# Moving short attention's turned probabilities from TensorE to DMAs and VectorE

### What is the reference?

```python
def _attention(q, k, v, bias):
    scores = jnp.einsum('bhqd,bhkd->bhqk', q, k) / jnp.sqrt(jnp.float32(hd))
    if bias is not None:
        scores = scores + bias[None, None]
    attn = jax.nn.softmax(scores, axis=-1)
    return jnp.einsum('bhqk,bhkd->bhqd', attn, v)

# x (16, 512, 256), 16 heads of 16
decay_bias = -jnp.abs(pos[None, :] - pos[:, None]) * (1.0 - decay_factor)
out_short = _attention(q, k_s, v_s, decay_bias)
out_long = _attention(q, k_l, v_l, None)
out = alpha * out_short + (1.0 - alpha) * out_long      # heads joined, then @ Wo
x = layernorm(x + out @ Wo)

def step(c, xt):                                        # over the 16 batches
    ft = sigmoid(xt @ wf.T + c @ uf.T + bf)
    it = sigmoid(xt @ wi.T + c @ ui.T + bi)
    gt = tanh(xt @ wc.T + c @ uc.T + bc)
    return ft * c + it * gt
h = tanh(x @ wo.T + c_final @ uo.T + bo)
x = layernorm(x + h)
```

### Which lines change?

In 25 short quarters (5, 7, ..., 53) the probabilities are not turned on TensorE. ScalarE and GpSimd write them in an order in which each block of 32 keys lies apart; 16 DMAs a quarter, issued by SyncE, move blocks of 32 partitions to other partition groups (SBUF to SBUF, 2 KB a row, 1 MB a quarter); VectorE turns 32 x 32 blocks, one instruction for a tile, two loops later (tiles 0 and 1) and three loops later (tiles 2 and 3). Such a quarter is weighed three loops after its scores and not one. The output sums of long and short attention have PSUM places of their own and are added by VectorE, half a batch at a time. To make room, the rings of keys and turned tiles are shorter and the queries are loaded and projected in five parts instead of three. Of the quarter ahead of a moved one, all four turned tiles are copied by ScalarE. The tasks of SECOND follow FIRST directly in a moved quarter.

```diff
-Q_PARTS = [(0, 2), (2, 9), (9, 16)]
+Q_PARTS = [(0, 2), (2, 4), (4, 8), (8, 12), (12, 16)]
...
-K_RING, P_RING, T_RING = 3, 6, 8
+K_RING, P_RING, T_RING = 2, 6, 4
+
+MOVED = range(5, 54, 2)
...
+BY_PE = [n for n in range(QUARTERS) if n not in MOVED]
+PE_TURNED = {4 * n + j: 4 * i + j for i, n in enumerate(BY_PE) for j in range(4)}
+WEIGHED_IN = {n: n + (3 if n in MOVED else 1) for n in range(QUARTERS)}
+WEIGHED = sorted(range(QUARTERS), key=lambda n: (WEIGHED_IN[n], n))
+WEIGHED_AT = {n: i for i, n in enumerate(WEIGHED)}
+
+HALVES = [n for n in WEIGHED if n % 2]
+TAKEN_AT = {n: i for i, n in enumerate(HALVES)}
...
+        apart_of = lambda n: apart[MOVED.index(n) % 2]
+        turned_of = lambda n, j: turned_moved[:, j] if n in MOVED else turned[:, j]
+        turned_by_act = lambda u: u % 2 == 0 or u // 4 + 1 in MOVED
+
+        BLOCKS_IN = 16 * 16
+
+        def slot_free(eng, u):
+
+            was = u - P_RING
+            if was in PE_TURNED:
+                eng.wait_ge(turn_full, PE_TURNED[was] + 1)
+            elif was >= 0:
+                eng.wait_ge(exp_done, was + 1)
...
+            def move(n):
+
+                sp.wait_ge(normed, 4 * (n + 1))
+                if n != MOVED[0]:
+                    sp.wait_ge(block_turned, 4 * MOVED.index(n))
+                for a in range(4):
+                    for r in range(4):
+                        sp.dma_start(blocks[32 * r:32 * r + 32, a, :, :, :], apart_of(n)[32 * a:32 * a + 32, r, :, :, :]).then_inc(blocks_in, 16)
...
+            for n in MOVED:
+                if n > 5 and n % 4 == 1:
+                    load_x(n // 4 + 2)
+                if n in (13, 29):
+                    load_queries(3 if n == 13 else 4)
+                move(n)
...
-                pool.tensor_scalar(probs[:, u % P_RING, :], probs[:, u % P_RING, :], inverse[:, u % 8:u % 8 + 1], share,
-                                   ALU.mult, ALU.mult).then_inc(normed, 1)
+                at = apart_of(n)[:, :, u % 4, :, :].rearrange("p r c j -> p r (c j)") if n in MOVED else probs[:, u % P_RING, :]
+                pool.tensor_scalar(at, at, inverse[:, u % 8:u % 8 + 1], share, ALU.mult, ALU.mult).then_inc(normed, 1)
...
+                dst = probs[:, u % P_RING, :]
+                if n in MOVED:
+                    src = src.rearrange("p (c r j) -> p c r j", c=TC, r=4)
+                    dst = apart_of(n)[:, :, u % 4, :, :].rearrange("p r c j -> p c r j")
+                    if MOVED.index(n) >= 2:
+                        act.wait_ge(blocks_in, BLOCKS_IN * (MOVED.index(n) - 1))
+                act.activation(dst, src, ACT.Exp, bias=least[:, u % 8:u % 8 + 1], scale=-1.0,
                                accum_out=total[:, u % 8:u % 8 + 1]).then_inc(exp_done, 1)
...
-            def take_outputs(b):
-
-                dve.wait_ge(weighed, 4 * (b + 1))
-                if b:
+            def take_outputs(n):
+
+                b, half, at = n // 4, half_of(n), TAKEN_AT[n]
+                dve.wait_ge(weighed, WEIGHED_AT[n] + 1)
+                if b and half == 0:
                     dve.wait_ge(ot_done, b)
-                dve.tensor_scalar(own[:, :, :], out_ps[:, b % 2, :, 0, :], mask[:, 0:1], None, ALU.mult).then_inc(out_step, 1)
-                dve.wait_ge(out_step, b + 1)
-                dve.scalar_tensor_tensor(ot[:, :, :], out_ps[:, b % 2, :, 1, :], mask[:, 1:2], own[:, :, :], ALU.mult, ALU.add).then_inc(out_taken, 1)
+                if at:
+                    dve.wait_ge(out_taken, at)
+                dve.tensor_copy(both[:, :, :], out_ps[:, half, 0, :, :]).then_inc(out_step, 1)
+                dve.wait_ge(out_step, 3 * at + 1)
+                dve.tensor_tensor(both[:, :, :], out_ps[:, half, 1, :, :], both[:, :, :], ALU.add).then_inc(out_step, 1)
+                dve.wait_ge(out_step, 3 * at + 2)
+                dve.tensor_scalar(own[:, :], both[:, 0, :], mask[:, 0:1], None, ALU.mult).then_inc(out_step, 1)
+                dve.wait_ge(out_step, 3 * at + 3)
+                dve.scalar_tensor_tensor(ot[:, half, :], both[:, 1, :], mask[:, 1:2], own[:, :], ALU.mult, ALU.add).then_inc(out_taken, 1)
+
+            def turn_blocks(n, j):
+
+                i = MOVED.index(n)
+                dve.wait_ge(blocks_in, BLOCKS_IN * (i + 1))
+                if i:
+                    dve.wait_ge(weighed, WEIGHED_AT[MOVED[i - 1]] + 1)
+                src = blocks[:, :, j, :, :].rearrange("p a c j -> p c a j")
+                dve.transpose(turned_moved[:, j, :, :].rearrange("p c (a i) -> p c a i", a=4), src).then_inc(block_turned, 1)
...
+                if n - 3 in MOVED:
+                    turn_blocks(n - 3, 2)
+                    turn_blocks(n - 3, 3)
                 if n < QUARTERS:
                     find_least(4 * n)
                     find_least(4 * n + 1)
-                if 1 <= n <= QUARTERS:
+                if n - 1 in BY_PE and not turned_by_act(4 * n - 1):
                     turn_out(4 * n - 1)
...
+                for done in HALVES:
+                    if n == WEIGHED_IN[done]:
+                        take_outputs(done)
+                if n - 2 in MOVED:
+                    turn_blocks(n - 2, 0)
+                    turn_blocks(n - 2, 1)
...
+                if n in MOVED:
+                    pe.wait_ge(block_turned, 4 * MOVED.index(n) + 4)
+                else:
+                    for j in range(PAIRS):
+                        emptied_after(pe, ("turn", 4 * n + j))
...
-                        last = pe.matmul(out_ps[rows, b % 2, half, :, :].rearrange("p h q -> p (h q)"), vals[b % 2][:, c, att, cols],
-                                         turned[:, (4 * n + j) % T_RING, c, :], start=(att == 0 and c == 0), stop=(att == 1 and c == TC - 1))
+                        last = pe.matmul(out_ps[rows, half, att, :, :].rearrange("p h q -> p (h q)"), vals[b % 2][:, c, att, cols],
+                                         turned_of(n, j)[:, c, :], start=c == 0, stop=c == TC - 1)
...
-                if 1 <= n <= QUARTERS:
+                if n - 1 in BY_PE:
                     turn(4 * n - 2)
                     turn(4 * n - 1)
                 for task in FIRST[n]:
                     work_on(task)
-                if 1 <= n <= QUARTERS:
-                    weigh(n - 1)
-                if n < QUARTERS:
+                if n in MOVED:
+                    for task in SECOND[n]:
+                        work_on(task)
+                for done in WEIGHED:
+                    if n == WEIGHED_IN[done]:
+                        weigh(done)
+                if n in BY_PE:
                     turn(4 * n)
                     turn(4 * n + 1)
-                for task in SECOND[n]:
+                for task in SECOND[n] if n not in MOVED else ():
```

More of the change, by code:

```diff
@@ L26 @@
 BIG = 3.0e38
-Q_PARTS = [(0, 2), (2, 9), (9, 16)]
+Q_PARTS = [(0, 2), (2, 4), (4, 8), (8, 12), (12, 16)]
+Q_RING = 8
+PART_IN = {4: 1, 10: 2, 26: 3, 42: 4}
 WARM_UPS = 16
@@ L54, in plan @@
     second[0] = [("v", (0, 2)), ("v", (0, 3))]
-    second[4] += [("q", (1, 0)), ("q", (1, 1))]
-    second[22] += [("q", (2, 0)), ("q", (2, 1))]
+    for n, part in PART_IN.items():
+        second[n] += [("q", (part, 0)), ("q", (part, 1))]
     for n in range(1, QUARTERS - 1):
         first[n].append(("k", n + 1))
[L59 to L62, removed]
+    for b in range(1, B):
+        for c in range(TC):
+            n = 4 * b - (2 if b > 1 else 3) + c
+            if n % 2 and n >= 5:
+                first[n].insert(0, ("v", (b, c)))
+            else:
+                second[n].append(("v", (b, c)))
     for g in range(len(GROUPS) - 3):
-        at = 8 * g + 9
+        at = 8 * g + 11
         a, b = GROUPS[g]
@@ L95, in place_tasks @@
     for n in range(-1, LAST):
-        if 1 <= n <= QUARTERS:
+        if 1 <= n <= QUARTERS and n - 1 not in MOVED:
             order += [("turn", 4 * n - 2), ("turn", 4 * n - 1)]
         order += FIRST[n]
-        if 0 <= n < QUARTERS:
+        if n in BY_PE:
             order += [("turn", 4 * n), ("turn", 4 * n + 1)]
@@ L146, in build @@
         vals = [vals0, vals1]
-        turned = sb("turned", [P, T_RING, TC, P])
+        turned, turned_moved = sb("turned", [P, T_RING, TC, P]), sb("turned_moved", [P, 4, TC, P])
         raw = sb("raw", [P, 3072])
         wq_h, wq_l = sb("wq_h", [P, KC, H], F32R), sb("wq_l", [P, KC, H], F32R)
-        xq_in, xq_h, xq_l = sb("xq_in", [P, KC, 7 * NQ]), sb("xq_h", [P, KC, 7 * NQ], F32R), sb("xq_l", [P, KC, 7 * NQ], F32R)
+        xq_in = raw[:, 2560:3072].rearrange("p (k n) -> p k n", k=KC)
+        xq_h, xq_l = sb("xq_h", [P, KC, 4 * NQ], F32R), sb("xq_l", [P, KC, 4 * NQ], F32R)
         probs = sb("probs", [P, P_RING, L])
+        apart0, blocks = sb("apart0", [P, 4, 4, TC, 32]), sb("blocks", [P, 4, 4, TC, 32])
+        apart = [apart0[:, :, :, :, :], raw[:, 0:2048].rearrange("p (r u c j) -> p r u c j", r=4, u=4, c=TC)]
         zeros = probs[:, P_RING - 1, 0:H]
```

(80 more changed lines are left out.)

4 lines of the change are left out of this document (2 added, 2 removed).

### What did one profiled run look like?

The page is one execution under the profiler, slowest core; times in us unless marked ns, Lnnn a source line. Parts: engine busy times, 40 slices in busy tenths (PEclk is TensorE's granted clock), DMA queues, the critical chain, the costliest instruction groups (busy, mean ns, idle before and its releaser), DMA issues.

```text
span 589.5 us, 13206 instructions; the slowest of 8 cores (582.7 to 589.5 us)
## 1 busy us (share of the span) xinstructions
PE 550.9 (93%) x4884; PEld 393.5 (67%) x4884; DVE 431.9 (73%) x1094; ACT 327.7 (56%) x806; POOL 300.5 (51%) x425
## 2 busy tenths in 40 slices
PE   8999979999999999999999999999999999998750
PEld 7667656777766777677766777667766777765530
DVE  2886878777886768777786868777877778777535
ACT  3566656556554755565554655556664566555214
POOL 1665564655565545645555455655564555343204
PEclk9999989999999999999999999999999999998965
DMA  7910410000101010010101010000101000000002
GB/s 178 246 37 1 124 52 2 4 34 1 38 0 38 1 36 3 1 37 2 38 0 38 2 37 1 9 31 1 37 2 37 1 1 2 1 2 1 1 2 71
DMA packets 11150, 16.97 MB, mean 29 GB/s; under 512 B 1296, under 2 KB 5968, under 8 KB 11088
## 3 DMA queue, kind: packets, MB, share of 16 engines
q1 hardware_dynamic: 10544, 15.73, 9.6%
q10 hardware_dynamic: 544, 0.39, 0.4%
HBM read 15.08 MB, written 1.05 MB: 27 GB/s over the span
## 4 chain that ended last, share of the span: by engine, by line
PE 80%; DVE 9%; ACT 5%; issue 2%; DMA 1%; POOL 1%; SPq 0%; ACTq 0%; POOLq 0%; DVEq 0%
PE work L703 35%; PE work L799 20%; PE scores_ps L790 10%; PE out_ps L816 10%; ACT probs L411 3%; PE scores_ps L823 2%; DMA x_in<-in_xT 1%; PE scores_ps L703 1%; DVE turned L592 1%; DVE least L584 1%; DVE vals L494 1%; DVE probs L581 1%; PE work L754 1%; PE work L711 1%; DVE x L540 1%
## 5 line engine op out<-in xcount | busy, mean ns | idle before, releaser
L299 POOL TENSOR_SCALAR probs<-probs,inverse,small 128x512 f32<-128x512 f32 x256 | 203.0, 798 | 219.1 <-DVE inverse L588 218.2
L416 ACT ACTIVATE turned<-work 128x512 f32<-128x512 f32 x128 | 76.4, 597 | 196.5 <-PE work L799 196.1
L799 PEld LDWEIGHTS work<-ident_sb,probs 128*128 128x128 f32 x1024 | 109.5, 141 | 72.5 <-issue 68.4
L799 PE MATMUL work<-ident_sb,probs 128*128 128x128 f32 x1024 | 147.3, 283 | 4.0 <-POOL probs L299 2.5
L592 DVE COPY turned<-work 128x512 f32<-128x512 f32 x128 | 87.5, 684 | 28.4 <-PE work L799 27.5
L411 ACT ACTIVATE probs<-probs,least 128x512 f32<-128x512 f32 x128 | 91.1, 713 | 3.2 <-DVE least L581 3.1
L581 DVE CUSTOM_DVE_ANT_0 probs<-scores_ps,dist_sb 128x512 f32<-128x512 f32 x128 | 85.5, 687 | 9.9 <-PE scores_ps L790 9.3
L411 ACT ACTIVATE probs<-scores_ps,least 128x512 f32<-128x512 f32 x128 | 87.1, 685 | 5.5 <-DVE least L584 5.4
L584 DVE TENSOR_REDUCE least<-scores_ps 128x1 f32<-128x512 f32 x128 | 83.7, 676 | 8.5 <-PE scores_ps L790 8.5
L790 PE MATMUL scores_ps<-keys,q_pairs 32*128 32x512 f32 x512 | 73.6, 645 | 0.7 <-ACT keys L392 0.7
L816 PE MATMUL out_ps<-turned,vals 128*32 128x128 f32 x2048 | 69.2, 275 | 4.2 <-DVE turned L592 4.1
(11 more groups left out here) (150 smaller groups left out, 720.5 us busy)
## 6 DMA issues: line engine op xcount, KB each, us to landing
x_in<-in_xT SPq DMA_DIRECT2D x16, 512.0 KB, 3.7
xq_in<-in_xq SPq DMA_DIRECT2D x2, 448.0 KB, 10.0
x<-in_x_own SPq DMA_DIRECT2D x1, 896.0 KB, 6.4
out<-xo SPq DMA_DIRECT2D x7, 128.0 KB, 1.8
x<-in_uc SPq DMA_DIRECT2D x1, 768.0 KB, 9.5
xo<-in_wx SPq DMA_DIRECT2D x1, 768.0 KB, 14.4
raw<-in_wk SPq DMA_DIRECT2D x2, 256.0 KB, 4.9
raw<-in_wv SPq DMA_DIRECT2D x1, 512.0 KB, 5.4
```

Of the source, the lines that this page charges most:

```text
L299: pool.tensor_scalar(probs[:, u % P_RING, :], probs[:, u % P_RING, :], inverse[:, u % 8:u % 8 + 1], share, ALU.mult, ALU.mult).then_inc(no ...
L416: act.activation(turned[:, u % T_RING, :, :].rearrange("p c n -> p (c n)"), bank_of(("turn", u)), ACT.Copy).then_inc(emptied[BANKS["turn", ...
L799: last = pe.transpose(dst[:, P * c:P * c + P], probs[:, u % P_RING, P * c:P * c + P], ident_sb[:, :])
```

### How fast was the old version?

| | |
|---|---|
| time, median of 3 runs (range) | 590.98 us (590.47 to 591.78) |
| profiled execution | 591.33 us, span of its slowest core 589.5 us |
| spans of the 8 cores | 582.7 to 589.5 us, mean granted clock 0.972 to 0.981 |
| TensorE matmul (PE) busy | 550.9 us, 93% |
| TensorE weight load (PEld) busy | 393.5 us, 67% |
| VectorE (DVE) busy | 431.9 us, 73% |
| ScalarE (ACT) busy | 327.7 us, 56% |
| GpSimd (POOL) busy | 300.5 us, 51% |
| DMA | 16.97 MB |
| the turns' matmuls (L799) | 1024, four to a tile, busy 147.3 us |
| share of the chain that ended last | PE 80%, DVE 9%, ACT 5% |

### Did it help?

Change in run time: +7.1%.

The kernel with the change takes 633.58 us (median; 630.75 to 633.9) against 591.05 us before, ratio 1.0708, 95% interval 1.0675 to 1.0741. It is 42.5 us slower; 552 us was forecast.

A forecast was written before the change was run, and what follows sets the result against it. TensorE was taken to set the pace in the steady stretch of quarters. 591 us less 53 us of turns gives a floor of 538; about 20 us of waits less 6 from overlap gives 552 us, 8 in 10 between 540 and 570.

The forecast's parts named there:

- 53 us, all on the path: TensorE's turns in 25 of 64 quarters: 100 taken away at 0.53 us each, 53 us, all expected to shorten the kernel.
- as the sum had it (7.3): TensorE in each quarter of the steady stretch: one pair of turns instead of two, 8.36 - 1.05 = 7.3 us.
- One row of the sum: Scores group from 265.88 to 274.24: four turns in two pairs of 1.02 and 1.09 us, about 0.53 us each.
- 0.4 us a quarter: TensorE waiting for scores to be read or moved blocks: 0.4 us over some 50 quarters, about 20 us.
- 6.8 of 7.3 us a quarter: VectorE's load after the change, up from 6.5 us a quarter: near full, in order, tied to ScalarE's exponentials.
- The 6 us that better overlap was to give back: Better overlap was to return 6 of the about 20 us of TensorE's waits.
- 0.6 us a pair of quarters: VectorE's extra small instructions for the outputs: some 0.6 us for each pair of quarters.
- the 14 of the forecast: Net loss added to 591 - 53: about 20 us of TensorE's waits, less 6 from better overlap.
- The rival that was named: SyncE issues of 0.7 to 0.8 us: with landing over 15 us, VectorE stops for blocks, 603 us; slower given 0.11.
- 0.38 to 0.48 us of the sum: SyncE's time for each DMA issue in the quiet part; 16 for a moved quarter take about 7.2 us.
- the 3.7 us of the sum: Landing of a moved quarter's DMAs after their issues: some 3.7 us, fitting within two quarters (14.6 us), 3 us spare.
- The price of a block turn: VectorE's 32x32 turns stand in for copies of 683 ns: 128 copies before, 100 turns and 28 copies after.

### Why was the prediction wrong?

The prediction: taking 100 turns at 0.53 us from TensorE saves 53 us; TensorE's new waits and the rest give back 14; 552 us. Measured: 633.58 us, 42.5 us above the kernel before.

- **The main cause** is where VectorE's block turns stand. VectorE works through its program in order, and between the scores of an even (long) quarter and their first reader it does block turns of an older quarter, two tiles at the end of the odd loop and two at the head of the even one. Scores, least, exponential, reciprocal, normalise, turn is one chain, and TensorE has nothing else to do when it arrives at the turn. The first least starts 3.36 us after the scores, not 1.20, and TensorE idles 2.30 us in each even loop, not 0.06. With the block turns cut to a sliver (187 ns each instead of 683) and all else kept the kernel took 580.6 us, 53 us less. With all of them kept but put into VectorE's own idle gaps of the odd loops, and moved by four larger DMAs a quarter in place of 16 (632.9 us by themselves, no gain), it took 596.3 us, 37 us less with the same work on VectorE. The 16 us between these two are the most that the amount of the block turns can account for. Putting only the first two leasts ahead of the block turns, with the weighing behind TensorE's turns, made it worse, 680.0 us, and 672.3 with the four larger DMAs as well: the reciprocals, a second link of the chain, then stood behind the block turns, and TensorE had nothing left to do while it waited.
- **"53 us, all on the path"** held as a saving and not as a gain. The odd loops went from 8.40 to 7.32 us in the median, as the sum had it (7.3), and to 7.61 on average. The even loops should have done the same and went from 8.12 to 10.34 us on average. One row of the sum was misread, without effect on the argument: the pair of turns of 1.09 us belongs to the next quarter, and the second pair of the quarter in question took 0.59 and 0.63 us, so that a tile cost 0.56 us and not 0.53.
- **The step that failed** is "0.4 us a quarter" for waits, 20 us in all. It was taken from VectorE's load over a pair of quarters (6.8 of 7.3 us a quarter), as if the work could be spread. The load came out as said: VectorE was busy for 447.5 us in place of 431.9, 0.3 us more a quarter over some 50. The wait did not. On core 0, loops 12 to 53, TensorE's idle time rose from 1.1 to 55.3 us, 1.3 us a loop and most of it in every second one. An average load said "near full"; it could not say which instruction stands ahead of which. The 6 us that better overlap was to give back had no row behind it, and no run shows them.
- **The clock was not in the sum.** Before, the granted clock in loops 12 to 53 was 1.00 throughout. After the change, with its idle gaps in every even loop, TensorE was at its 1.2 GHz level for 27.3 us there on core 0 and for 13.7 to 34.1 us on the eight cores, 34.1 on the slowest; at half speed 27.3 us cost at most 27.3 / 2 = 13.7 us, an estimate. The Trainium skill, "TensorE: Matmul & The Clock Gate", section "Terms", gives the same rule, a penalty of about the throttled time multiplied by 1 - K/N; the estimate by it is the same 13.7 us, with K/N = 1/2. The books for those loops: 347.1 - 42 x 1.05 (turns) + 54.2 (idle) + 13.7 (clock) = 370.9 against 375.7 us measured; the 4.8 us left were not taken apart.
- **What stands around the change was taken as nearly free** (0.6 us a pair of quarters, on VectorE) and is not: with nothing moved, only the shorter rings, the output sums by halves, the queries in five parts and the new order of loads and projections, the kernel took 604.8 us, 14 us more than before. Which of these parts it is was not tried. In the nine loops 54 to 62, behind the last moved quarter's scores, they cost 5.7 of the 9.6 us by which the change is longer; with the block turns cut to a sliver the loops take 82.9 us, as with nothing moved (82.8). That these 14 us equal the 14 of the forecast is chance: those were meant for waits.
- **The rival that was named**, issues of 0.7 to 0.8 us that hold VectorE up, named the right side (603 us) for a reason that the runs refute. Issues did take longer than the 0.38 to 0.48 us of the sum, 10.8 to 11.0 us for 16 and not 7.2, and SyncE appears in the chain of waits with 14% of the span. But VectorE stood idle for 0.2 us in all ahead of its block turns, and with 4 issues a quarter in place of 16 the kernel took 632.9 us. Landing was quicker than the 3.7 us of the sum: 2.0 us from issue in the median. The Trainium skill, "DMA: Bandwidth & Descriptors", section "Anatomy of one DMA — SWDGE (gpsimd) path", states for DMAs that GpSimd issues a fixed cost of about 2.0 us, with the time to move the bytes on top; in this trace SyncE's DMAs of 64 KB took 2.0 us with the bytes included, and those of 256 KB, in the kernel with four, 2.5 to 2.6.
- **TensorE coming too early** is a smaller part of the truth. Without the block turns even loops still take 8.2 us on average (7.97 median) and not 7.3, with 0.73 us idle: TensorE is through with scores, keys and weighing after some 3.5 us (1.07 + 1.40 + 1.08), and the first normalised tile is turned at 4.38 us. The pair of turns that stood ahead of the loop's own tiles had also covered that chain; this is read from these times, and no run puts such a pair back. For this reason, and for the 14 us, 552 us was out of reach even with block turns for nothing (580.6 us).
- **The price of a block turn** was right: 683 ns for a tile of 128 x 512, as a copy. The Trainium skill, "VectorE: DVE Perf Modes", section "The three transpose paths", says that VectorE turns 32 x 32 blocks only, which is why the moves are needed. The trace agrees in what it can show: the moves did not hold VectorE up (0.2 us idle ahead of all 100 block turns).

### What carries over to other kernels?

Work that leaves the engine that bounds the kernel lands in another engine's program, and its place there counts more than its amount: look for every link that the other engine has in the chain back to the first one (here a least and a reciprocal), and put the new work where that engine waits for ScalarE's exponentials anyway, not ahead of a link that is ready. Here that took back 37 of 53 us and still left the kernel at 596.3 us, 5 above the one before, so price what stands around the move as well. A share of busy time cannot show a wrong place; the time from a result to its first reader can, and the trace has it. Idle gaps of the engine that sets the pace can be paid for a second time in its clock. A queue that appears in the chain that ended last may only be keeping step: take its work down to a quarter before you believe it. And look at the clock of every core before you read a few microseconds out of two runs.

### What did the runs show of the hardware?

An issue on SyncE for a copy within SBUF took about 0.6 us whether it moved 64 KB in 32 partitions or 256 KB in 128 (16 took 10.8 us, 4 took 2.4 us). That is not a price of copies within SBUF: the issue of the same 512 KB load of a batch from memory took 0.37 us in the middle of the kernel before and with nothing moved, 0.58 us among the 16 moves a quarter of the change, and 0.37 and 0.60 us by turns with the block turns in the gaps. What makes it longer stays open.

Moving 1 MB within SBUF for every second quarter, 43 MB in all against 17, left the other engines' instructions as long as they were: a least took 670 ns (676 before), a normalise of a tile that TensorE turns 799 (798), ScalarE's copy of a turned tile 596 (597).

Idle gaps of one to two microseconds, one or two in every second loop, went with a lower clock of TensorE. In loops 12 to 53 of core 0 the change had 55.3 us of idle time, no gap longer than 2.0 us, and 27.3 us at 1.2 GHz; with the block turns cut to a sliver there were 22.4 us of idle time, the longest gap 1.9 us, and no time at 1.2 GHz. Over the whole kernel the mean granted clock was 0.972 before and 0.947 after on core 0, and 0.917 on core 5 with the leasts first and the weighing last, where the gaps are longest (up to 4.3 us in those loops).
